# Scores in halves, projections spread over two steps, and router steps in another order, in a transformer tower with a routed expert layer

## The chip, the core and the metric

The kernel runs on one core of a Trainium2 chip. A core has five engines, each with its own queue in which instructions run in order: TensorE (PE in the rows; its weight loads are PEld), VectorE (DVE), ScalarE (ACT), GpSimd (POOL) and SyncE (SP), which only issues transfers here. They wait for each other on semaphores, all written by hand in this kernel. The metric is the device time of one execution in microseconds; lower is better.

## The reference

Sixteen sequences of 128 tokens go through an embedding, one attention layer and one layer of experts. Everything is float32.

```python
h = _L0_tok_ref(x, ...)                        # token, position and 2-d grid embeddings, layer norm
h = h + _L0_attn_ref(_layernorm(h), W_q, W_k, W_v, W_o, gamma, beta)
h = h + _L0_ffn_ref(_layernorm(h), g1, g2, W1, b1, W2, b2)

# attention, 8 heads of 16
attn = softmax(Q K^T / 4);  out = (attn V) W_o^T
y = out + x;  return layer norm of y, with gamma and beta

# experts: 8 groups of 8 experts, two groups and two experts in each are chosen
v1, i1 = top_k(xt @ g1, 2);  w1 = softmax(v1)
v2, i2 = top_k(einsum('td,gde->tge', xt, g2), 2);  w2 = softmax(v2)
h = relu(xt W1 + b1);  y = h W2 + b2           # weighted by w1 and w2, four experts for a token
```

## The kernel before

**Stages.** The embedding of all sixteen sequences comes first (to about 36 us). Then the attention runs one sequence (a "batch" in the code) at a time, a step of the loop `batch(b)` on each engine, b from 0 to 21. The router works on chunks of four sequences, in stages some steps behind: `stage(b, k)` gives the chunk whose last sequence was k steps ago. When a chunk's picks are known, GpSimd sends each token's row to the regions of its four experts in device memory, sixteen indirect transfers for a chunk (`dispatch`, L502). After the last, the expert tiles run: 128 tiles of 128 rows, with TensorE, ScalarE and VectorE, and GpSimd sending each tile's output rows (L527). Four loads, additions and stores end the kernel.

**A step of the attention.** In step b TensorE computes the first scores of sequence b+1 (`scores_for_max`, L618, four matmuls into four banks of `scores`), the context of sequence b (L645, into bank `context`), the output projection of b-1 (`out_proj`, L665, into bank `projected`), turns the negated maxima that VectorE found (L1263, two operations of two heads' pairs each; turned at L624 into bank `turned`, copied by ScalarE at L878), turns back the context (L653), computes the scores again in turned form with the maxima subtracted (`scores_turned`, L630 and L633), and turns the normalised context (L660, into `turned`). ScalarE takes the exponentials of the turned scores in two halves (L882), and VectorE divides the context by the row sums (`normed_context`, L1271 and L1273). VectorE adds the residual (L1283) and takes its statistics (L1289).

**Pairs.** Queries, keys, values and the turned inputs are made for two sequences at once, all through the one bank `projected`: `pair_turned` (L583), `pair_queries` (L589), `pair_keys` (L594, two matmuls that fill the bank), `pair_values` (L601), each copied out by ScalarE (L859, L863, L867, L873). `projected_free` makes each writer wait until the last reader is done. The tables `turned_at`, `keys_at` and `values_at` say in which step each pair's work is due.

**Norms and router.** A chunk's variances are aggregated (L1299), ScalarE guesses the inverse root by a logarithm and an exponential (`first_guess`, L914 and L917), VectorE polishes it (`polished`, L1308 to L1311), and ScalarE applies it (L923 for the attention's norm, `attention_normed`; L933 for the router's rows, `hidden_normed`, four activations). VectorE's `hidden` (L1321 to L1328) lies between the two. The router's rows are turned (L674), the logits made (L681), and VectorE picks: `first_picks` (five operations of `best`, then L1349), `second_picks` (`best` again, then the gap of the two top values and the sum of the picks), `pair_weights` (L1368 to L1370), `first_rows` (L1378, L1383) and `placing` (L1391 to L1408), which ends in the payload that GpSimd waits for. TensorE's `router_ranks` (L695 to L700) stand between the picks and `first_rows`. GpSimd's `combine_weights(c)` (L487 to L494) are needed only at the kernel's end, by the bias part.

The order on every engine is that of the code; no scheduler changes it.

## Time and profile before

| | us |
|---|---|
| median of 3 runs (lowest, highest) | 417.94 (416.78, 419.03) |
| the profiled execution | 418.39 |
| its span, first to last instruction | 416.60 |
| TensorE busy | 278.7 (67%) |
| VectorE busy | 263.4 (63%) |
| GpSimd busy | 219.7 (53%) |
| ScalarE busy | 163.7 (39%) |

The mean granted TensorE clock was 0.822 of full speed. No engine is busy throughout. The chain of work that ended last goes through TensorE for 32% of the span, VectorE 23%, time in which an engine waited for nothing that the profile shows 13%, SyncE's queue 11%, transfers 8%, GpSimd 7% and ScalarE 5%. Busy times are read by stage, since the limits differ: the attention and the router to 195 us, the last sends to 217 us, and the expert tiles behind them.

### The profile page before, as it was taken

How to read it: one execution, taken by the hardware profiler on the slowest of the kernel's cores; microseconds unless marked ns; L12 is line 12 of the kernel's file. 1: busy time of each engine (PE TensorE's matmuls, PEld its weight loads, DVE VectorE, ACT ScalarE, POOL GpSimd, SP SyncE). 2: the span in 40 equal slices, each digit the busy share in tenths (PEclk: the TensorE clock that was granted, in tenths of full speed). 3: DMA queues.
4: the chain of work that ended last, by engine and by line, in shares of the span. 5: the costliest groups of instructions: out<-in, count | busy, mean ns of one | idle time of the engine just before them, and what ended most of it. 6: DMA issues, size and time to landing. Idle time of an engine off the chain costs nothing.

```text
span 416.6 us, 9247 instructions
## 1 busy us (share of the span) xinstructions
PE 278.7 (67%) x2414; PEld 230.6 (55%) x2415; DVE 263.4 (63%) x897; ACT 163.7 (39%) x457; POOL 219.7 (53%) x271
## 2 busy tenths in 40 slices
PE   2363877877887785032003999898998989897800
PEld 1151545655655553021003989798987979886600
DVE  3999663465966967637001777687876767674137
ACT  2002344674583562230002556455654645452100
POOL 7211000010077478677780677777777777777700
PEclk9995599988988958555555999999999999998655
DMA  2699950000011011010759665553333333221077
GB/s 51 201 350 349 352 174 1 2 2 2 2 54 52 2 54 53 26 52 32 160 114 312 132 140 129 121 130 92 85 87 88 91 84 90 66 51 21 0 270 234
DMA packets 57976, 44.85 MB, mean 108 GB/s; under 512 B 9101, under 2 KB 53737, under 8 KB 57945
## 3 DMA queue, kind: packets, MB, share of 16 engines
q1 hardware_dynamic: 46168, 31.97, 28.4%
q0 software_dynamic: 6144, 8.56, 7.0%
q10 hardware_dynamic: 5632, 3.95, 3.2%
q8 instruction: 14, 0.23, 0.2%
q14 instruction: 18, 0.14, 0.1%
HBM read 30.46 MB, written 18.16 MB: 117 GB/s over the span
## 4 chain that ended last, share of the span: by engine, by line
PE 32%; DVE 23%; issue 13%; SPq 11%; DMA 8%; POOL 7%; ACT 5%; POOLq 0%; ACTq 0%; DVEq 0%
PE scores L773 4%; DVE stage_area L1263 4%; SPq L363 4%; PE routed L783 4%; POOL dispatched_rows L502 3%; PE context L783 3%; SPq L357 3%; POOL expert_outputs L527 3%; DMA stage_area<-dispatched_rows 3%; DMA expert_outputs<-stage_area 3%; DVE h L1533 2%; PE scores L766 2%; PE scores L618 2%; PE turned L773 2%; PE projected L773 2%
## 5 line engine op out<-in xcount | busy, mean ns | idle before, releaser
L527 POOL DMA_INDIRECT expert_outputs<-stage_area x128 | 125.9, 983 | 51.1 <-issue 26.9
L502 POOL DMA_INDIRECT dispatched_rows<-experts,pick_row x64 | 62.7, 980 | 49.9 <-DVE experts L1408 31.6
L1043 ACT ACTIVATE stage_area<-scores,stage_area 128x128 f32<-128x128 f32 x128 | 47.0, 367 | 70.5 <-PE scores L773 69.0
L766 PE MATMUL scores<-ident,stage_area 128*128 128x128 f32 x128 | 37.8, 295 | 37.1 <-DMA stage_area<-dispatched_rows 30.8
L1488 DVE COPY stage_area<-scores 128x128 f32<-128x128 f32 x128 | 36.1, 282 | 35.7 <-PE scores L766 35.4
L773 PE MATMUL scores<-stage_area 128*128 128x128 f32 x256 | 54.5, 295 | 0.0
L1036 ACT COPY stage_area<-experts 128x258 f32 x128 | 50.8, 398 | 8.4 <-DVE stage_area L1492 7.1
L766 PEld LDWEIGHTS scores<-ident,stage_area 128*128 128x128 f32 x128 | 18.6, 145 | 43.6 <-issue 31.1
L773 PEld LDWEIGHTS scores<-stage_area 128*128 128x128 f32 x256 | 41.3, 201 | 1.1
L783 PE MATMUL routed<-experts,stage_area 128*128 x256 | 40.2, 281 | 0.3 <-ACT stage_area L1043 0.2
L783 PE MATMUL context<-experts,stage_area 128*128 x256 | 40.0, 280 | 0.0
L474 POOL TENSOR_TENSOR h<-h,bet_a 128x512 f32<-128x512 f32 x4 | 5.4, 1344 | 58.1 <-ACT stage_area L902 58.1
L783 PEld LDWEIGHTS routed<-experts,stage_area 128*128 128x128 f32 x256 | 34.5, 195 | 0.9 <-issue 0.9
L783 PEld LDWEIGHTS context<-experts,stage_area 128*128 128x128 f32 x256 | 34.5, 196 | 0.2 <-issue 0.2
L1263 DVE TENSOR_REDUCE stage_area<-scores 128x4 f32<-128x512 f32 x32 | 20.6, 684 | 21.7 <-PE scores L618 21.6
L1499 DVE TENSOR_SCALAR stage_area<-routed,stage_area 128x128 f32<-128x128 f32 x64 | 22.4, 351 | 11.7 <-PE routed L783 10.0
L1499 DVE TENSOR_SCALAR stage_area<-context,stage_area 128x128 f32<-128x128 f32 x64 | 22.5, 351 | 11.2 <-PE context L783 10.1
L1492 DVE TENSOR_SCALAR stage_area<-turned,stage_area 128x128 f32<-128x128 f32 x64 | 22.4, 350 | 7.3 <-PE turned L773 6.5
L773 PE MATMUL turned<-stage_area 128*128 128x128 f32 x128 | 26.3, 287 | 0.0
L773 PE MATMUL projected<-stage_area 128*128 128x128 f32 x128 | 26.3, 288 | 0.0
L1492 DVE TENSOR_SCALAR stage_area<-projected,stage_area 128x128 f32<-128x128 f32 x64 | 22.4, 350 | 4.4 <-PE projected L773 3.5
L882 ACT ACTIVATE stage_area<-scores 128x512 f32<-128x512 f32 x32 | 17.3, 590 | 10.7 <-PE scores L633 10.7
(225 smaller groups left out, 527.5 us busy)
## 6 DMA issues: line engine op xcount, KB each, us to landing
experts<-in_L_ffn_W_dram SPq DMA_DIRECT2D x12, 1024.0 KB, 11.8
stage_area<-dispatched_rows SPq DMA_DIRECT2D x128, 66.0 KB, 2.0
experts<-expert_outputs SPq DMA_DIRECT2D x4, 1024.0 KB, 9.1
dispatched_rows<-pad_rows SPq DMA_DIRECT2D x57, 66.0 KB, 3.8
experts<-in_L_ffn_W_dram ACTq DMA_DIRECT2D x2, 1024.0 KB, 8.3
expert_outputs<-stage_area POOLq DMA_INDIRECT x128, 2.2
experts<-in_L_ffn_W_dram SPq DMA_DIRECT2D x2, 896.0 KB, 12.0
dispatched_rows<-experts,pick_row POOLq DMA_INDIRECT x64, 2.3
```

Of the source, the lines that this page charges most:

```text
L502: nc.gpsimd.indirect_dma_start(x_rows, bass.IndirectOffsetOnAxis(ap=pick_row[:, c % 2, q, j:j + 1], axis=0), payload[:, c % 2, q, j, :], N ...
L527: nc.gpsimd.indirect_dma_start(y_rows, bass.IndirectOffsetOnAxis(ap=x_t[:, r, D:D + 1].bitcast(U32), axis=0), y_t[:, r, :], None, bounds_c ...
L766: nc.tensor.transpose(x_bank[r % 2][:, 0:128], x_t[:, r, 0:D], ident[:]).then_inc(s("xT_t_ps"), 1)
L773: nc.tensor.matmul(h_bank[k][r % 2][:, 0:128], w1[:, k, :], xT_t[:, r % 2, :], start=True, stop=True).then_inc(s(f"h_ps{k}"), 1)
L783: ins = nc.tensor.matmul(y_bank[r % 2][:, 0:128], hT_t[:, r % 2, k, :], w2[:, k, :], start=(k == 0), stop=(k == FC - 1))
L882: nc.scalar.activation(probsT[:, b % 2, 2 * half:2 * half + 2, :, :].rearrange("p i g t -> p i (g t)"), scores[:, 2 * half:2 * half + 2, 2 ...
L1036: nc.scalar.copy(w_now[:, r % W_BUFS, :], experts[:, bass.ds(e, 1), 0:FF + FC].squeeze(1)).then_inc(s("w1_now"), 1)
L1043: nc.scalar.activation(hT_t[:, r % 2, 0, :], h_bank[0][r % 2][:, 0:128], ACT.Relu, bias=w_now[:, r % W_BUFS, FF:FF + 1]).then_inc(s("hT0"), 1)
L1263: V.tensor_reduce(neg_max[:, b % 2, 64 * half:64 * half + 64].rearrange("p (i u) -> p i u", u=32)[:, :, 0:HB], scores[:, 2 * half:2 * half ...
L1488: V.tensor_copy(xT_t[:, r % 2, :], x_bank[r % 2][:, 0:128]).then_inc(s("xT_t"), 1)
L1492: V.tensor_scalar(hT_t[:, r % 2, 1, :], h_bank[1][r % 2][:, 0:128], w_now[:, r % W_BUFS, FF + 1:FF + 2], 0.0, ALU.add, ALU.max).then_inc(s ...
L1499: V.tensor_scalar(y_t[:, r, :], y_bank[r % 2][:, 0:128], x_t[:, r, D + 1:D + 2], None, ALU.mult).then_inc(s(f"y_tile{r % 2}"), 1)
```

## The change

It has five parts.

1. The first scores are made and waited for in halves: heads' pairs 0 and 1 need only the first half of the exponentials before, and VectorE's first maximum only the first two matmuls.
2. The keys of a pair from pair 3 on are made in two steps: queries ahead of the turned scores of step 2q-3, the first half of the keys behind them, the second half of the keys ahead of the turned scores of step 2q-2. Values and the next pair's turned inputs share the bank in its two halves. The turned scores now stand ahead of the context's transposes.
3. `out_proj` writes into the bank `turned`, and the residual reads it there; the turned maximum waits for the residual. The residual stands between the two maxima.
4. The gate's weights are made on ScalarE (an exponential, a logarithm, an exponential), with one multiplication left on VectorE.
5. VectorE's router steps stand in another order, as do ScalarE's guess for the router's rows and GpSimd's weights of chunk 2.

```diff
@@ GpSimd
-                if c < RC - 1:
+                if c < RC - 2:
                     combine_weights(c)
+            combine_weights(RC - 2)
             combine_weights(RC - 1)
@@ TensorE
-            def scores_for_max(b):
-                pe.wait_ge(s("kT"), b // 2 + 1)
-                ge(pe, "probs", 2 * b)
-                for i in range(HQ):
+            def scores_for_max(b, half):
+                pe.wait_ge(s("kT"), 2 * (b // 2) + 2)
+                ge(pe, "probs", 2 * b - 1 + half)
+                for i in (2 * half, 2 * half + 1):
                     ins = nc.tensor.matmul(scores[:, i, 0:256], queries_of(b, i), keys_of(b, i), start=True, stop=True)
                 ins.then_inc(s("scores"), 1)
             def max_turned(b):
                 pe.wait_ge(s("neg_max"), 2 * b + 2)
+                ge(pe, "y", b - 1)
@@ def out_proj(b)
-                projected_free("y", b + 1)
-                nc.tensor.matmul(PB[:, 256:384], cxT[:], w_T[:, W_O, :], start=True, stop=True
+                nc.tensor.matmul(OB[:, 256:384], cxT[:], w_T[:, W_O, :], start=True, stop=True
@@ TensorE, def batch(b)
-                for q in due(keys_at, b):
-                    pair_queries(q)
-                if b != 2:
-                    for q in due(values_at, b):
-                        pair_values(q)
+                before_second_scores(b)
                 for c in stage(b, 2):
                     router_rows(c)
+                if more:
+                    scores_turned(b + 1)
                 if b < B:
                     context_back(b)
-                if more:
-                    scores_turned(b + 1)
                 for c in stage(b, 2):
                     router_logits(c)
-                for q in due(keys_at, b):
-                    pair_keys(q)
+                after_second_scores(b)
                 if b < B:
                     context_out(b)
-                if b == 2:
-                    for q in due(values_at, b):
-                        pair_values(q)
-                for q in due(turned_at, b):
-                    pair_turned(q)
@@ TensorE, ahead of the loop over steps
             pe.wait_ge(s("b1T"), 2 * FC)
-            scores_for_max(0)
+            scores_for_max(0, 0)
+            scores_for_max(0, 1)
+            projected_free(("v_heads", 1), ("xaT", 2))
             pair_values(0)
+            pair_turned(1, 256)
             max_turned(0)
-            pair_turned(1)
@@ ScalarE
             def gaps(c):
                 act.wait_ge(s("top_gap"), c + 1)
-                nc.scalar.activation(pairs_of(1, c), pairs_of(1, c), ACT.Exp).then_inc(s("gap_exp"), 1)
+                nc.scalar.activation(w1, w1, ACT.Exp).then_inc(s("gap_exp"), 1)
+                act.wait_ge(s("gap_exp"), 3 * c + 1)
+                nc.scalar.activation(w0, w1, ACT.Ln, bias=ones_ne[:, 0:1]).then_inc(s("gap_exp"), 1)
+                act.wait_ge(s("gap_exp"), 3 * c + 2)
+                nc.scalar.activation(w0, w0, ACT.Exp, scale=-1.0).then_inc(s("gap_exp"), 1)
@@ VectorE, def batch(b)
                 if b + 1 < B:
                     maxima(b + 1, 0)
+                if 0 < b <= B:
+                    residual(b - 1)
                 if b + 1 < B:
                     maxima(b + 1, 1)
                 if 0 < b <= B:
-                    residual(b - 1)
                     residual_stats(b - 1)
+                for c in stage(b, 0):
+                    attention_variances(c)
                 for c in stage(b, 4):
                     pair_weights(c)
+                    first_rows(c)
                 for c in stage(b, 1):
                     hidden(c)
-                for c in stage(b, 0):
-                    attention_variances(c)
+                for c in stage(b, 3):
+                    second_best(c)
                 if b < B:
                     normed_context(b)
                 if b == 0:
                     input_moments(3, CH, B)
+                for c in stage(b, 0):
+                    polished(c, 0, "y_moments")
                 for c in stage(b, 4):
-                    first_rows(c)
                     placing(c)
```

`before_second_scores(b)` makes the queries due in step b and the second half of the keys due in step b-1; `after_second_scores(b)` makes the first half of the keys, then values and turned inputs. Pair 2 still has all of its keys in step 2.

**TensorE, step 4.** From the first scores of sequence 5 to the turned ones, before (a row is an instruction or a run of like ones, with the semaphores it waits for):

```order
L618 MATMUL scores<-stage_area 128x256 [waits probs,kT]
L618 MATMUL scores<-stage_area 128x256 x3
L645 MATMUL context<-stage_area 32x128 [waits cx,probs,v_heads]
L645 MATMUL context<-stage_area 32x128 x7
L665 MATMUL projected<-w_T,stage_area 128x128 [waits kT,cxT]
L624 MATMUL turned<-ident,stage_area 128x128 [waits neg_max]
L601 MATMUL projected<-w_T,stage_area 128x128 [waits y]
L601 MATMUL projected<-w_T,stage_area 128x128
L653 MATMUL context<-ident,stage_area 128x128 [waits cT_heads]
L653 MATMUL context<-ident,stage_area 128x128
L630 MATMUL scores<-stage_area 128x128 [waits nmT]
L630 MATMUL scores<-stage_area 128x128 x3
```

and now:

```order
L642 MATMUL scores<-stage_area 128x256 [waits probs,kT]
L642 MATMUL scores<-stage_area 128x256
L642 MATMUL scores<-stage_area 128x256 [waits probs,kT]
L642 MATMUL scores<-stage_area 128x256
L670 MATMUL context<-stage_area 32x128 [waits cx,probs,v_heads]
L670 MATMUL context<-stage_area 32x128 x7
L689 MATMUL turned<-w_T,stage_area 128x128 [waits cxT]
L649 MATMUL turned<-ident,stage_area 128x128 [waits y,neg_max]
L592 MATMUL projected<-stage_area,w_k 128x256 [waits kT]
L655 MATMUL scores<-stage_area 128x128 [waits nmT]
L655 MATMUL scores<-stage_area 128x128 x3
```

The scores are in two pieces with a wait each, `out_proj` goes to `turned`, the turned maximum waits for the residual (`y`) too, a keys matmul stands where the values did, and the context's transposes (L653 before) are no longer ahead of the turned scores.

**ScalarE, steps 4 and 5.** From the copy of step 5's maximum to the first activation of the router's rows, before:

```order
L878 COPY stage_area<-turned 128x128 [waits nmT_ps]
L863 COPY stage_area<-projected 128x256 [waits qT_ps]
L914 ACTIVATE guess<-spread_of,eps 128x4 [waits aggregated,eps_here]
L917 ACTIVATE guess<-guess 128x4 [waits var_log]
L902 ACTIVATE stage_area<-h,xa_shift,xa_rstd 128x128 [waits y] x2
L882 ACTIVATE stage_area<-scores 128x512 [waits scoresT] x2
L894 COPY stage_area<-turned 128x128 [waits cxT_ps]
L867 COPY stage_area<-projected 128x512 [waits kT_ps]
L933 ACTIVATE experts<-h,shift,rstd_of 128x4x128 [waits router_consts,h1_moments]
```

and now (L887 is the queries' copy, L926 the inputs' norm, L906 the exponentials, L891 a keys copy, L918 the context's):

```order
L913 COPY stage_area<-context 128x256 [waits c_ps,cT_ps]
L902 COPY stage_area<-turned 128x128 [waits nmT_ps]
L887 COPY stage_area<-projected 128x256 [waits qT_ps]
L926 ACTIVATE stage_area<-h,xa_shift,xa_rstd 128x128 [waits y] x2
L906 ACTIVATE stage_area<-scores 128x512 [waits scoresT] x2
L891 COPY stage_area<-projected 128x256 [waits kT_ps]
L918 COPY stage_area<-turned 128x128 [waits cxT_ps]
L938 ACTIVATE guess<-spread_of,eps 128x4 [waits aggregated,eps_here]
L941 ACTIVATE guess<-guess 128x4 [waits var_log]
L957 ACTIVATE experts<-h,shift,rstd_of 128x4x128 [waits router_consts,h1_moments]
```

The guess (L914 and L917 before, L938 and L941 now) went from ahead of the exponentials to behind the context's copy.

**VectorE, step 16.** The router's work for chunk 2 and the norm of chunk 3, from `first_rows` before:

```order
L1378 TENSOR_TENSOR wide<-one_hot,routed 128x256 x2
L1383 TENSOR_REDUCE pair_vals<-wide 128x4x8 x2
L1391 TENSOR_TENSOR wide<-pair_vals,one_hot 128x4x32 x2
L1396 TENSOR_REDUCE pick_vals<-wide 128x4x4 x2
L1403 TENSOR_TENSOR experts<-pick_vals,pair_vals 128x4x2 x2
L1406 CAST pick_row<-pick_vals 128x16
L1408 COPY experts<-destination 128x16
L1308 SCALAR_TENSOR_TENSOR rstd_of<-spread_of,guess 128x4
L1309 SCALAR_TENSOR_TENSOR rstd_of<-rstd_of,guess 128x4
L1310 SCALAR_TENSOR_TENSOR rstd_of<-rstd_of,guess 128x4
L1311 SCALAR_TENSOR_TENSOR shift<-spread_of,rstd_of 128x4
```

and from `pair_weights` now:

```order
L1408 TENSOR_TENSOR pair_vals<-pair_vals 128x4x9
L1416 TENSOR_TENSOR wide<-one_hot,routed 128x256 x2
L1421 TENSOR_REDUCE pair_vals<-wide 128x4x8 x2
L1345 SCALAR_TENSOR_TENSOR rstd_of<-spread_of,guess 128x4
L1346 SCALAR_TENSOR_TENSOR rstd_of<-rstd_of,guess 128x4
L1347 SCALAR_TENSOR_TENSOR rstd_of<-rstd_of,guess 128x4
L1348 SCALAR_TENSOR_TENSOR shift<-spread_of,rstd_of 128x4
L1429 TENSOR_TENSOR wide<-pair_vals,one_hot 128x4x32 x2
L1434 TENSOR_REDUCE pick_vals<-wide 128x4x4 x2
L1441 TENSOR_TENSOR experts<-pick_vals,pair_vals 128x4x2 x2
L1444 CAST pick_row<-pick_vals 128x16
```

The polishing of chunk 3's norm (L1308 before, L1345 to L1348 now) stands ahead of `placing` (L1391 to L1408 before, L1429 on now), and of the three gate operations one is left.

## Rows read from the trace of the kernel before

**Rows 1.** Timeline, GpSimd: start us, us, engine line, operation, xcount, [idle before].
```profile
191.17 0.65 POOL L487 TENSOR_TENSOR combine<-one_hot,pair_vals 128x256 f32<-128x256 bf16 x1
...
195.24 1.01 POOL L502 DMA_INDIRECT dispatched_rows<-experts,pick_row  x1 [0.69 <-DVE experts L1408]
...
214.35 0.97 POOL L502 DMA_INDIRECT dispatched_rows<-experts,pick_row  x1 [0.30 <-issue]
...
230.43 1.01 POOL L527 DMA_INDIRECT expert_outputs<-stage_area  x1 [11.75 <-DVE stage_area L1499]
```

**Rows 2.** Busy us by stage: length, then each engine, TensorE clock, DMA share, GB/s.
```profile
97.34:151.13 53.79, 41.60 (x496) 29.29 (x495) 42.68 (x144) 28.06 (x78) 25.95 (x30) 0.86 0.08 26
151.13:195.24 44.11, 17.54 (x123) 11.63 (x123) 26.91 (x94) 12.88 (x30) 33.06 (x42) 0.58 0.14 43
```

**Rows 3.** Timeline of step 4, a plain step of the attention, all engines.
```profile
76.76 0.71 PE L618 MATMUL scores<-stage_area 32*128 32x256 f32 x8
...
77.53 1.29 DVE L1263 TENSOR_REDUCE stage_area<-scores 128x4 f32<-128x512 f32 x2 [2.60 <-PE scores L618]
...
77.98 0.49 PE L665 MATMUL projected<-w_T,stage_area 128*128 128x128 f32 x2
...
78.88 0.33 PE L624 MATMUL turned<-ident,stage_area 128*128 128x128 f32 x1 [0.41 <-DVE stage_area L1263]
...
79.24 0.27 ACT L878 COPY stage_area<-turned 128x128 f32<-128x128 f32 x1 [0.75 <-PE turned L624]
...
79.62 0.38 PE L653 MATMUL context<-ident,stage_area 128*128 128x128 f32 x2
...
79.93 0.50 PE L630 MATMUL scores<-stage_area 32*128 32x128 f32 x8
...
80.28 0.29 DVE L1273 TENSOR_TENSOR stage_area<-context,stage_area 128x128 f32<-128x128 f32 x1
...
81.17 1.08 ACT L882 ACTIVATE stage_area<-scores 128x512 f32<-128x512 f32 x2 [0.55 <-PE scores L633]
...
82.40 0.71 PE L618 MATMUL scores<-stage_area 32*128 32x256 f32 x8 [0.82 <-ACT stage_area L882]
```

**Rows 4.** Timeline of step 14: out_proj and the residual that waits for it.
```profile
153.30 0.80 PE L665 MATMUL projected<-w_T,stage_area 128*128 128x128 f32 x2
...
154.21 0.29 DVE L1283 TENSOR_TENSOR y<-projected,stage_area 128x128 f32<-128x128 f32 x1 [0.50 <-PE projected L665]
```

**Rows 5.** Timeline of steps 0 and 1, VectorE: moments of the inputs, next maxima.
```profile
55.42 0.17 DVE L1092 TENSOR_TENSOR nt_a<-stats 128x12 f32<-128x12 f32 x1
...
58.43 1.28 DVE L1263 TENSOR_REDUCE stage_area<-scores 128x4 f32<-128x512 f32 x2
```

**Rows 6.** Timeline of steps 5 and 6: turned scores, exponentials, hidden rows, maximum's copy.
```profile
85.62 0.50 PE L630 MATMUL scores<-stage_area 32*128 32x128 f32 x8
...
88.93 1.06 ACT L882 ACTIVATE stage_area<-scores 128x512 f32<-128x512 f32 x2
...
90.51 2.94 ACT L933 ACTIVATE experts<-h,shift,rstd_of 128x512 f32<-128x512 f32 x4
...
93.59 0.28 ACT L878 COPY stage_area<-turned 128x128 f32<-128x128 f32 x1
```

**Rows 7.** Timeline of the tail, VectorE: residual, first_rows, placing, polishing, placing again.
```profile
165.24 0.28 DVE L1283 TENSOR_TENSOR y<-projected,stage_area 128x128 f32<-128x128 f32 x1
...
167.60 0.75 DVE L1378 TENSOR_TENSOR wide<-one_hot,routed 128x256 f32<-128x256 bf16 x2 [0.62 <-PE routed L700]
...
169.17 0.49 DVE L1391 TENSOR_TENSOR wide<-pair_vals,one_hot 128x128 f32<-128x128 f32 x2
...
170.53 0.15 DVE L1308 SCALAR_TENSOR_TENSOR rstd_of<-spread_of,guess 128x4 f32<-128x4 f32 x1
...
193.37 0.63 DVE L1391 TENSOR_TENSOR wide<-pair_vals,one_hot 128x128 f32<-128x128 f32 x2
```

**Rows 8.** Timeline of step 11, VectorE beside GpSimd's combine weights.
```profile
133.97 1.67 DVE L1336 TENSOR_TENSOR rt_a<-rest,top 128x288 bf16<-128x288 f32 x1
```

More of the change, by code:

```diff
@@ L970, in batch @@
                     exps(b + 1, 1)
+                for q in due(queries_at, b):
+                    keys_copy(q, 0, last=int(q == 2))
+                    if q == 2:
+                        keys_copy(q, 1, 256)
+                values, turned = due(values_at, b), due(turned_at, b)
+                for q in turned:
+                    act.wait_ge(s("xaT_ps"), q + 1)
+                for q in values:
+                    values_copy(q)
+                for q in turned:
+                    pair_turned_copy(q)
                 if b < B:
                     cxT_copy(b)
[L973 to L979 removed]
+                for c in stage(b, 1):
+                    first_guess(c, 1)
                 for c in stage(b, 0):
@@ L1003, in _ @@
             queries_copy(1)
[L1004 removed]
+            keys_copy(1, 0, last=1)
+            keys_copy(1, 1, 256)
             for b in range(LATEST):
@@ L1437, in batch @@
                     polished(c, 1, "h1_moments")
-                for c in stage(b, 0):
-                    polished(c, 0, "y_moments")
             others_scaled()
```

119 lines of the change are left out of this document (70 added, 49 removed).

## The prediction, as it went on record

> **What bounds the kernel now.** I read the views from the end backwards: the chain of work that ended last, then GpSimd's instructions in order of time, then the steps of the attention on all engines. From 217 us on the expert tiles run as before, and nothing in the change touches them; what matters is when the last dispatched row lands. GpSimd sends chunk 3's sixteen rows without a pause, from 195.24 to the last at 214.35 [rows 1], 1.27 us each, and the expert part follows. Before the first of them it had chunk 2's combine weights, from 191.17, and then idled 0.69 us for VectorE's payload of chunk 3 [rows 1]. So two things end within 0.7 us of each other: GpSimd's queue, and VectorE's router path of chunk 3. The time is set by when chunk 3's sends start. Ahead of that lie the attention steps (one per sequence, some 5.6 to 9 us), whose last one feeds chunk 3.
>
> In the busy times by stage VectorE has 42.68 of 53.79 us between 97.34 and 151.13, and only 26.91 of 44.11 us in the tail behind it, where TensorE has 17.54 [rows 2]: the tail is a chain of latencies, the stretch before it is nearly VectorE's own.
>
> **A plain attention step, before.** Step 4 [rows 3]: scores start 76.76; VectorE's two maxima run from 77.53 for 1.29; the turned maximum 78.88; its copy 79.24; the context's transpose 79.62; turned scores 79.93; exponentials 81.17 for 1.08 (two of 0.54); next scores 82.40. That is 5.64 us.
>
> **The same step, after.** Call the start of the turned scores S. They no longer stand behind the context's transpose, so in step 4 they start where it started, 79.62 - 78.88 = 0.74, and I take 0.80 instead of 1.05 after the turned maximum: a gain of 0.25. Now the context's transpose starts behind them, at about S+1.10. Its normalisation took from 79.62 to 80.57 [rows 3], 0.95, so the context is ready at S+2.05, is turned, and only behind that, at S+2.25, can the first half of the next scores start. The exponentials' first half is done at S+1.24+0.54, which would allow S+1.93, so the split in halves gains 2.47-2.25 = 0.22 and not 0.54. A half of the scores takes TensorE 0.33 and reaches VectorE 0.44 after its start.
>
> The new wait: the residual stands between the two maxima and needs out_proj, which stands 77.98-76.76 = 1.22 behind the scores' start [rows 3]. Its result reached VectorE 0.91 after its start at the lower TensorE clock, of which 0.80 was the matmul [rows 4]; at the higher clock the matmul takes 0.49, which gives 0.6. So the residual runs at 1.82, the second maximum from 2.02 to 2.67, and the turned maximum starts 2.7 behind the first scores instead of 2.12. It waits for both, since the residual now reads the turned bank. Behind this wait on VectorE are the second maximum and everything else of the step; behind TensorE's are the turned scores. Period: 2.25+2.70+0.80 = 5.75 against 5.64, a loss of 0.1 in a step with projections in front, and up to 0.4 where none is. In steps 1 to 4 nothing else is late, so I count 0.1 to 0.4 for each.
>
> **Start.** VectorE's moments of the other twelve sequences stand behind step 0's normalised context: 55.42, and the next maximum is held until 58.43 [rows 5], so the block takes 3.0. After, that context comes 1.25 to 1.4 later, behind the turned scores, and the whole block and the next maximum with it. The prologue's two extra operations ahead of the first turned maximum (0.5) vanish in the same wait. Step 2, where keys, values and the next pair's transposes follow each other through one bank, gains about 0.9 back, because two of the copies overlap. Carried step by step: first maxima of step 1 1.3 late, scores of batch 6 (82.40) late by **+1.1**.
>
> **Steps 5, 9, 13, where the guess moves.** Before, the exponentials of step 5 waited on ScalarE behind the guess: S at 85.62, start 88.93, where 86.86 was possible [rows 6], so 2.07 lost. After, the guess stands behind the exponentials and the context copy. But VectorE's polishing needs the guess and stands ahead of the next step's maxima, and the hidden rows' four activations need the polishing. That gives S+4.75 for their start, where before they started at 90.51, S+4.89; and they hold the copy of the next maximum until 93.59 [rows 6]. So most of the 2.07 is not kept. TensorE's work that stood between that copy and S is shorter, which is worth about 1.0. With the same working the lag of S behind the old trace is, for steps 5 to 14: +1.4, +0.5, +0.45, +0.55, +0.35, +1.1, +1.3, +0.65, +0.35, +1.1. In the even steps of a chunk's logits the values and transposes are now ahead of the context's output, a loss of 0.8, and in steps 7 and 11 the second best's first five operations fill time in which VectorE waited, a gain of 0.6 to 1.2. I end with **+1.1** at the last batch's turned scores, and with bounds of -1.5 and +3.
>
> **Tail.** In step 15 the second best now stands ahead of the last context (2.2 us of VectorE), which costs another 0.25: the last residual comes at 166.6 for 165.24, and chunk 2's ranks at 168.8 for 167.60 [rows 7]. Then first_rows (1.57), and now chunk 3's polishing before chunk 2's placing: before, it waited from 169.17 to 170.53 [rows 7], so 1.36 is gained. Polishing ends 171.2 instead of 171.3. From there to chunk 3's payload nothing is reordered: 23.8 us, less the 0.14 by which an operation of placing ran longer beside the combine weights (0.63 at 193.37 for 0.49 at 169.17) [rows 7]. The gate's three small VectorE operations become one and two activations: here they lie under the ranks (167.60), so they are worth nothing. Chunk 3's sends start at 194.95 for 195.24.
>
> The Trainium skill (SBUF — State Buffer, SBUF: two separate sides) says that a VectorE operation with two SBUF inputs and a GpSimd operation lock each other out for a whole instruction. The row shows 0.14; by the rule up to one GpSimd operation, 0.75, might be saved, and the sum would be -0.9 and not -0.3.
>
> **GpSimd.** Chunk 2's weights (3.4 us, 191.17 to 194.55) leave the queue ahead of chunk 3. Chunk 2's payload comes at 172.8, since placing is now behind polishing; its sixteen sends end at 193.1. That is earlier than 194.95, so the 3.4 us buy nothing by themselves: VectorE is late next. They cost nothing either: two blocks of 3.4 from 215 end at 222, ahead of the first output row at 230.43 [rows 1]. Without that cover they would cost 3.4.
>
> **Sum.** +1.1 (attention) +0.25 (last context) -0.15 (rounding through the ranks) -1.36 -0.14 = -0.3. The profiled execution took 418.39 (span 416.60), so 418.1; the median of the runs before is 417.94, 0.45 lower, so **417.6**.
>
> **Rivals.**
> *A, the attention comes out ahead.* For it: the 2.07 of step 5 [rows 6], the maxima that may start half a score earlier, and VectorE's short waits filled. Against: the residual's wait and the moments. It decides if the lag at the last batch is below -0.7. With -1.5, chunk 3's path gains 2.9 and chunk 2's sends end at 190.5, so GpSimd no longer binds: 415.0. If the lag is only zero, 1.4 is gained: 416.5, still a tie. Chance of a gain over 0.5%: 0.29.
> *B, the residual's wait is paid in every step.* The second maximum stands behind out_proj in fifteen steps. If the order of the transposes gives back nothing in the steps where TensorE's clock is at its lower level, each keeps 0.2 to 0.4 and the lag reaches +3.5: 420.0 and above, 420.5 as its middle. It decides from that lag of +3.5 at the last batch, which the tail's 1.4 no longer brings within 2.1. Chance 0.23.
> *C, contention.* Chunk 0's weights on GpSimd lay beside a VectorE operation that took 1.67 [rows 8] where its like takes 0.46. The weights now fall on other operations; if none is hit, 1.2 less, else the same. This lies inside the range and is part of the tie.
> *D, chunk 3 waited for GpSimd alone.* Then leaving out the 3.4 would be the whole effect. The idle 0.69 [rows 1] speaks against it.
>
> **How the numbers follow.** Tie (-2.1 to +2.1 us, C and D within it) 0.48, A 0.29, B 0.23. A difference under 0.5%, 2.1 us, is about what a measurement of this kernel cannot tell from none. The range takes the tie, and A and B to a little beyond their middles (415.0 and 420.5): 414.6 to 420.8.
>
> **What would show it.** Right: the second maximum waits for the residual, about 0.7 idle in plain steps; the first maximum of step 1 at 59.7; the exponentials of step 5 about 1.24 behind S, and the hidden rows' activations still some 4.8 behind S; polishing of chunk 3 directly behind first_rows; GpSimd idle about 1.8 ahead of chunk 3's sends, which start near 195; the weights of chunks 2 and 3 behind them. Wrong: sends of chunk 3 before 193 or after 197, no wait between the maxima, or an expert part that is not 200 us.

## The result, and the profile after

The changed kernel takes 421.95 us (median; 421.15 to 424.28), the kernel before 417.76 us beside it: ratio 1.0108, 95% interval 1.0059 to 1.0157. The prediction was 417.6 with a range of 414.6 to 420.8: it is wrong, and the time lies above the range. The profiled execution of the changed kernel took 421.15 us (span 419.4), that of before 418.39 (416.6), so of the 4.2 us between the medians the two traces show 2.8. Medians here are of all executions of a kernel; ratios and intervals leave out the slow ones, over 1.5% above the fastest of the same kernel.

Lines have moved: L642 is now the scores, L649 the turned maximum, L655 and L658 the turned scores, L1300 the maxima, L1320 the residual, L906 the exponentials, L957 the hidden rows, L1446 the payload's last step. Times of before are in the groups of rows above.

The timeline of GpSimd of the changed kernel:

```profile
197.80 0.97 POOL L502 DMA_INDIRECT dispatched_rows<-experts,pick_row  x1 [1.83 <-DVE experts L1446]
...
217.86 0.65 POOL L487 TENSOR_TENSOR combine<-one_hot,pair_vals 128x256 f32<-128x256 bf16 x1
...
233.07 1.01 POOL L528 DMA_INDIRECT expert_outputs<-stage_area  x1 [8.39 <-DVE stage_area L1540]
```

Chunk 3's sends start at 197.80 where they started at 195.24 [rows 1], and the first output row is 2.64 later: the expert part is the same. GpSimd idles 1.83 ahead of them (1.8 was expected), and the weights of chunks 2 and 3 lie hidden behind. So the place is as predicted and the time is not: VectorE's payload comes 2.6 us late, and not 0.3 early, and the sends start behind the 197 that the prediction named as a sign of being wrong.

Where that came from is seen at the starts of the scores of each batch (before and after, us): batch 2 57.33 and 55.73, batch 3 63.05 and 64.45, batch 4 71.06 and 75.44, batch 6 82.40 and 87.09, batch 9 106.42 and 108.44, batch 11 121.01 and 122.14, batch 15 151.13 and 152.15. Six us are lost in two steps, and over half is won back later. These are the two steps in the timeline of TensorE, changed kernel:

```profile
55.73 0.74 PE L642 MATMUL scores<-stage_area 32*128 32x256 f32 x8
...
59.88 0.48 PE L649 MATMUL turned<-ident,stage_area 128*128 128x128 f32 x1 [2.41 <-DVE stage_area L1300]
60.72 0.81 PE L655 MATMUL scores<-stage_area 32*128 32x128 f32 x8 [0.35 <-ACT stage_area L902]
...
64.45 1.24 PE L642 MATMUL scores<-stage_area 32*128 32x256 f32 x8
...
68.41 0.47 PE L649 MATMUL turned<-ident,stage_area 128*128 128x128 f32 x1 [0.98 <-DVE stage_area L1300]
...
75.44 0.71 PE L642 MATMUL scores<-stage_area 32*128 32x256 f32 x8
```

and what held them, on VectorE:

```profile
55.34 0.17 DVE L1129 TENSOR_TENSOR nt_a<-stats 128x12 f32<-128x12 f32 x1
...
58.35 0.68 DVE L1300 TENSOR_REDUCE stage_area<-scores 128x4 f32<-128x512 f32 x1
58.95 0.28 DVE L1320 TENSOR_TENSOR y<-turned,stage_area 128x128 f32<-128x128 f32 x1
```

The scores of batch 2 came 1.6 us earlier than before, the moments of the other sequences did not (55.34 for 55.42 [rows 5]), and so TensorE idled 2.41 us. Nearly all of the 1.6 is an accident of this execution, in which TensorE had its higher clock already at the scores of batch 1 (50.53; 0.71 us for the eight, 1.24 in the kernel before). When the changed kernel ran again (build a_same below), the scores of batch 2 (57.24) and the moments (56.84) were both 1.5 us later, and TensorE idled 2.40: the idle time comes from the order, the moments now standing right ahead of these scores. Behind it every matmul is longer: eight scores 1.24 us where a plain step has 0.71. The busy times by stage (length, engines, TensorE's granted clock, DMA share, GB/s) say what it is. Before, then after:

```profile
58.00:74.00 16.00, 11.96 (x163) 8.10 (x161) 6.68 (x19) 7.81 (x21) 1.26 (x1) 1.00 0.01 3
```

```profile
58.00:74.00 16.00, 12.32 (x105) 8.35 (x105) 4.73 (x15) 5.84 (x15) 1.26 (x1) 0.57 0.01 2
...
74.00:90.00 16.00, 12.39 (x171) 8.32 (x172) 7.32 (x25) 9.59 (x29) 0.00 (x0) 1.00 0.01 3
```

Nearly the same busy time, but 105 matmuls and not 163: the granted clock was 0.57 on average, that is, mostly 1.2 GHz in place of 2.4. A step is a chain in which each engine waits for the one before it, and there the whole of a longer matmul counts.

The tail's stage answers to rows 2:

```profile
101.55:152.15 50.60, 39.93 (x496) 27.26 (x495) 39.48 (x135) 29.30 (x82) 25.29 (x28) 0.89 0.08 27
152.15:197.80 45.65, 20.13 (x124) 13.65 (x123) 26.55 (x94) 14.55 (x36) 30.94 (x35) 0.50 0.13 44
```

The tail has 0.50 where it had 0.58. From the last turned scores (157.43) to chunk 2's first picks (161.87) it takes 4.44 us; before it took 2.56 (155.52 to 158.08). Its first eight logits:

```profile
159.94 1.82 PE L705 MATMUL routed<-g,xfT 128*128 128x72 f32 x8
```

A plain step (maxima, residual, turned maximum, exponentials, changed kernel):

```profile
81.26 0.74 PE L642 MATMUL scores<-stage_area 32*128 32x256 f32 x8
82.00 0.69 DVE L1300 TENSOR_REDUCE stage_area<-scores 128x4 f32<-128x512 f32 x1 [1.06 <-PE scores L642]
83.03 0.29 DVE L1320 TENSOR_TENSOR y<-turned,stage_area 128x128 f32<-128x128 f32 x1 [0.33 <-PE turned L689]
83.24 0.68 DVE L1300 TENSOR_REDUCE stage_area<-scores 128x4 f32<-128x512 f32 x1
83.97 0.33 PE L649 MATMUL turned<-ident,stage_area 128*128 128x128 f32 x1 [0.98 <-DVE stage_area L1300]
84.67 0.50 PE L655 MATMUL scores<-stage_area 32*128 32x128 f32 x8
85.91 1.09 ACT L906 ACTIVATE stage_area<-scores 128x512 f32<-128x512 f32 x2 [0.33 <-PE scores L658]
87.09 0.74 PE L642 MATMUL scores<-stage_area 32*128 32x256 f32 x8
```

The turned maximum is 2.71 behind the scores (2.7 was predicted), the turned scores 0.70 behind that (0.80), the next scores 2.42 behind those (2.25), the step 5.83 (5.75). One term inside was wrong and cost nothing here: the first maximum starts 0.74 behind the scores and not 0.44, so half of the scores reaches VectorE hardly before all of them did (0.77 [rows 3]), and VectorE idles 0.33 ahead of the residual and not 0.7.

### The profile page after: what moved, and what is told of

It is laid out like the page before. It is cut to its first block, busy times and chain, and to the rows that moved or that the text cites. A ratio compares the mean times of both kernels' runs of the same rounds, so it can differ in the third digit from the quotient of the medians.

```text
span 419.4 us, 9273 instructions
## 1 busy us (share of the span) xinstructions
PE 276.8 (66%) x2414; PEld 227.3 (54%) x2415; DVE 260.2 (62%) x889; ACT 166.7 (40%) x473; POOL 220.1 (52%) x271
## 4 chain that ended last, share of the span: by engine, by line
PE 31%; DVE 16%; issue 12%; SPq 10%; POOL 8%; DMA 7%; ACT 4%; POOLq 0%; DVEq 0%; ACTq 0%
POOL expert_outputs L528 5%; SPq L363 4%; PE scores L797 3%; POOL dispatched_rows L502 3%; SPq L357 3%; PE context L807 3%; PE routed L807 3%; PE scores L655 3%; DMA stage_area<-dispatched_rows 3%; DMA expert_outputs<-stage_area 3%; DVE h L1574 2%; DVE stage_area L1300 2%; PE scores L790 2%; PE scores L658 2%; ACT experts L957 2%
## 5 line engine op out<-in xcount | busy, mean ns | idle before, releaser
L1300 DVE TENSOR_REDUCE stage_area<-scores 128x4 f32<-128x512 f32 x32 | 21.7, 683 | 9.5 <-PE scores L642 9.5
L906 ACT ACTIVATE stage_area<-scores 128x512 f32<-128x512 f32 x32 | 17.4, 594 | 13.9 <-PE scores L658 13.9
```

What stands on the lines that cost most here:

```text
L906: nc.scalar.activation(probsT[:, b % 2, 2 * half:2 * half + 2, :, :].rearrange("p i g t -> p i (g t)"), scores[:, 2 * half:2 * half + 2, 2 ...
L1300: V.tensor_reduce(neg_max[:, b % 2, 64 * half:64 * half + 64].rearrange("p (i u) -> p i u", u=32)[:, :, 0:HB], scores[:, 2 * half:2 * half ...
```

## The experiments

Two theories. **T**: the loss is the clock in steps 1 to 3, and again from 148 us on. **R**: the residual's wait between the maxima is paid in every step. Below, "time" is the median, and the ratio is to the kernel before on the same chip.

### The clock in the first steps

Moments ahead of the normalised context:

```diff
+                if b == 0:
+                    input_moments(3, CH, B)
                 if b < B:
                     normed_context(b)
-                if b == 0:
-                    input_moments(3, CH, B)
```

> The changed kernel with one thing moved: VectorE's moments of the other twelve sequences stand ahead of step 0's normalised context, where VectorE idled 2.32 us, and not behind it. Theory T (clock): the loss came from TensorE idling 2.41 us ahead of the turned maximum at 59.88, after which it ran at the lower clock from 60 to 74; without that idle time it stays at 2.4 GHz, scores of batch 4 (75.44, 4.4 late) come back to within 1.5 us of the old trace's 71.06, and the whole is 2.5 to 4.3 us shorter than the changed kernel: 417.7 to 419.5. Theory R (residual's wait in every step): only the 1.3 us by which the moments themselves came late is saved, much of it absorbed; 420.6 to 422.

Transposes whose result nobody reads, called fills from here on:

```diff
+            def keep_busy(n, bank):
+                for i in range(n):
+                    nc.tensor.transpose(bank[:, 384:512], ident[:], ident[:])
...
+                if b == 1:
+                    keep_busy(12, RB)
                 if more:
                     max_turned(b + 1)
```

> The changed kernel plus twelve transposes of the identity into the router's bank (nobody reads them there, and it is free until step 5) on TensorE, ahead of the turned maximum of step 1, so in its 2.41 us of idle time. No wait and no order changes for anybody else, so only the clock can. Theory T: granted clock 1.0 from 60 to 74 where it was 0.5, turned scores of batch 2 in 1.2 instead of 2.15 us, 2 to 4 us shorter: 418 to 420. Theory R: nothing gained, 421.5 to 422.5.

The residual behind both maxima:

```diff
-                if 0 < b <= B:
-                    residual(b - 1)
                 if b + 1 < B:
                     maxima(b + 1, 1)
                 if 0 < b <= B:
+                    residual(b - 1)
                     residual_stats(b - 1)
```

> The changed kernel with the residual behind both maxima again (the turned bank still makes the turned maximum wait for it). Theory R: the turned maximum follows the first scores by 2.4 to 2.5 instead of 2.71 us, in about fifteen steps, 3 us or more come back: 418.5 to 419.5. Theory T: the wait is worth 0.2 in a plain step and is mostly taken up by other waits, and the low clock in steps 1 to 3 stays: 421 to 422.

Fills in steps 14 and 15 (`keep_busy(6, PB)` and `keep_busy(5, PB)` in the same place, behind a wait for the last values):

> The changed kernel plus six transposes of the identity into the projections' bank (done with by then) in step 14's idle time of TensorE (1.44 us ahead of 147.73) and five in step 15's (1.05 us ahead of 156.17). Theory T: the granted clock stays at 1.0 from 148 into the 160s, the last turned scores, logits and contexts run at 2.4 GHz, 1.5 to 2.5 us shorter than the changed kernel: 419.5 to 420.5. Theory R: no gain, 421.5 to 423, slower by what the extra transposes hold up.

Measured: moments 418.14 us (1.0017, 0.998 to 1.0053); fills of step 1 420.10 (1.0044, 1.0013 to 1.0075); residual 422.33 (1.0075, 1.0034 to 1.0116); fills of steps 14 and 15 421.37 (1.006, 1.003 to 1.009). Twelve fills that change no order and no wait gave back some 2 us by the medians. Timeline of TensorE with them:

```profile
57.23 0.74 PE L646 MATMUL scores<-stage_area 32*128 32x256 f32 x8
...
58.80 1.47 PE L603 MATMUL routed<-ident 128*128 128x128 f32 x12
61.38 0.33 PE L653 MATMUL turned<-ident,stage_area 128*128 128x128 f32 x1 [1.11 <-DVE stage_area L1306]
...
72.15 0.71 PE L646 MATMUL scores<-stage_area 32*128 32x256 f32 x8
```

From the scores of batch 2 to those of batch 4 it is 14.92 us, where the changed kernel took 19.71 (55.73 to 75.44), and the granted clock is 1.00 from 58 to 74. The residual did what R asks: the turned maximum follows the scores by 2.38 (76.36 to 78.74), and two steps took 5.53 and 5.47. In the time nothing is seen of it: 1.0075 lies beside the 1.0108 of the changed kernel, within both intervals. R forecast 418.5 to 419.5 and falls as the main cause; a small gain is not ruled out. The fills of steps 14 and 15 missed: the clock fell behind the 1.44 us in which TensorE idles in step 13, ahead of both.

Does the clock fall because of the idle time? Two more kernels, told of below (c_fill and c_secondbest), had the moments early and nothing else changed up to step 7. With a_moments they are three executions with the same instructions there; timelines of TensorE, first a_moments, then c_secondbest, which c_fill matches within 0.1 us up to batch 6:

```profile
57.76 0.71 PE L642 MATMUL scores<-stage_area 32*128 32x256 f32 x8
...
60.44 0.33 PE L649 MATMUL turned<-ident,stage_area 128*128 128x128 f32 x1 [0.98 <-DVE stage_area L1300]
61.13 0.50 PE L655 MATMUL scores<-stage_area 32*128 32x128 f32 x8 [0.35 <-ACT stage_area L902]
...
71.22 0.71 PE L642 MATMUL scores<-stage_area 32*128 32x256 f32 x8
```

```profile
57.84 0.71 PE L642 MATMUL scores<-stage_area 32*128 32x256 f32 x8
60.53 0.47 PE L649 MATMUL turned<-ident,stage_area 128*128 128x128 f32 x1 [0.98 <-DVE stage_area L1300]
61.36 0.81 PE L655 MATMUL scores<-stage_area 32*128 32x128 f32 x8 [0.35 <-ACT stage_area L902]
```

Up to 60.5 the starts agree within 0.1 us, with the same 0.98 idle. (The clock had risen a little earlier in the second: its sixteen context matmuls of step 0 took 0.90 us, 1.08 in the first. Whether that bears on the fall is open.) Then one has the higher clock, and its scores of batch 4 at 71.22; the other has the lower, and them at 76.02. **4.8 us is what the clock alone costs in steps 1 to 3**, the same as with the twelve fills and without, and for equal instructions it falls in one execution and not in the next. It fell here behind 0.98 us of idle time, so 2.41 us are not needed for it. So T became T': the kernel sets how likely a fall is, not whether it comes. The granted clock from 58 to 74 us, in all profiles of this study, one for each build:

| builds | profiles | granted clock, 58 to 74 us |
|---|---|---|
| before, and variants of it (two with fills) | 5 | 1.00, 1.00, 1.00, 1.00, 0.89 |
| changed (one with the residual behind the maxima), moments late and no fills in steps 0 to 3 | 4 | 0.57, 0.68, 0.58, 0.61 |
| changed, moments early | 4 | 1.00, 1.00, 0.57, 0.57 |
| changed, fills in step 1 or steps 0 to 3, moments late or early | 6 | 1.00, 1.00, 1.00, 0.96, 1.00, 1.00 |

Four of four against none of six is a clear difference; two of four with the moments early is too few to place between them.

> The changed kernel once more, unedited, so that it stands on one chip beside the next three and its spread is known. Theory T': in step 1 TensorE idles 2.41 us; what the clock then does in 60 to 74 differs between executions of the same instructions (two executions with the moments early have the same instruction times up to 58 us, one kept 2.4 GHz and had the scores of batch 4 at 71.22, one fell to 1.2 GHz and had them at 76.02), and the changed kernel falls in most of them: median 421 to 422.5, with mean granted clocks of 0.81 to 0.82. Rival: the 421.95 was chance, the median is that of before within 1 us.

> The changed kernel with the moments ahead of step 0's normalised context and 4, 8, 6 and 6 transposes of the identity into the router's bank ahead of the turned maxima of steps 0 to 3. Theory T': the clock never falls in 54 to 74, scores of batch 4 at 71 to 72.5 in the profile, and the executions at 420 and above that the moments alone still had (4 of 12) are gone; median 416.5 to 418. Rival: the fall has nothing to do with TensorE's idle time; median and spread as with the moments alone, 418 and more.

Measured: the changed kernel again 423.10 us (1.0144, 1.0105 to 1.0183), mean clocks 0.805 to 0.816. Moments and fills 417.66 (1.0005, 0.9975 to 1.0034), two of twelve executions above 420, against three of twelve with the moments alone (a fourth took 419.61). T' has it in the fills' direction; beside the moments alone the fills' own gain is inside the error.

### The tail

The kernel before with the tail's part (polishing and first_rows ahead of placing, weights last), and with the weights' move alone:

> The kernel before with the tail's part of the change alone: VectorE's step takes the attention's variances, the gate and first_rows, then the polishing of the new chunk and only then the placing; both last combine weights stand behind chunk 3's sends. Theory: chunk 3's polishing no longer waits 1.36 us behind chunk 2's placing, nothing else moves, so the sends of chunk 3 come 1.3 to 1.6 us earlier relative to the last residual than the 30.0 us of before (165.24 to 195.24), and the time is 416.4 to 416.8. Rival: chunk 2's sends, later by the polishing and first_rows, become the bound, and nothing is gained: 417.5 to 418.5.

> The kernel before with chunk 2's combine weights behind chunk 3's sends, nothing else. Theory: GpSimd's queue and VectorE's path tied within 0.69 us, so VectorE is late next and at most 0.15 us is gained (an operation of placing no longer beside GpSimd's): sends at the last residual + 29.8 to 30.0, 417.7 to 418.0. Rival D (chunk 3 waited for GpSimd alone): the whole 3.4 us, 414.5.

Measured: 418.61 us (1.0033, 0.9986 to 1.0079) and 417.58 (0.9991, 0.9965 to 1.0017). For the tail's part the time tells nothing and the trace does: from the last residual (168.85) to chunk 3's first send (197.36) it takes 28.51 where it took 30.00 [rows 1, 7]. The 1.5 us of the prediction are there. In that execution the residual itself was late by 3.6. Of that 2.2 were there by batch 4, where the edit has no instruction yet: the clock rose later (scores of batch 2 at 58.93 for 57.33) and was down again from 60 to 64 us. The other 1.4 came from step 7 on, where the edit has some, and is not taken apart. The weights' move gave nothing:

```profile
195.32 0.96 POOL L502 DMA_INDIRECT dispatched_rows<-experts,pick_row  x1 [3.93 <-DVE experts L1409]
```

GpSimd idles 3.93 in place of working 3.4 and idling 0.69, and the sends start at 195.32 for 195.24: rival D falls.

### The last steps, and the best version

Fills from step 13 on, with the moments early:

```diff
+                keep_busy({13: 10, 14: 10, 15: 8, 16: 16, 19: 24}.get(b, 0), PB)
+                if b == 16:
+                    pe.wait_ge(s("y_moments"), RC)
+                    keep_busy(16, PB)
+                    pe.wait_ge(s("h1_here"), RC)
+                    keep_busy(12, PB)
                 if more:
                     max_turned(b + 1)
...
                 after_second_scores(b)
+                if b == 15:
+                    keep_busy(16, PB)
```

> The changed kernel with the moments ahead of step 0's normalised context (as in the earlier run) and transposes of the identity into the projections' bank on TensorE wherever it idles from step 13 on: 10, 10 and 8 ahead of the turned maxima or in their place in steps 13 to 15, 16 ahead of the last context's transpose, 16, 16 and 12 between chunk 2's ranks and chunk 3's rows (each group behind a wait on work that runs just then), 24 ahead of chunk 3's ranks. Theory T (the clock is what the last steps and the router's chunk 3 pay for): granted clock 1.0 through most of 148 to 190 where it was 0.5, router rows, logits and ranks of chunk 3 in about half their 0.45, 1.95 and 2.2 us, chunk 3's sends 2.5 to 4 us earlier than with the moments alone, 414 to 416. Rival: VectorE and ScalarE hide it or the extra transposes hold work up: 417.5 to 419.

Moments early, and in step 15 the second best behind the normalised context:

> The changed kernel with the moments ahead of step 0's normalised context and, in step 15 only, the second best's five operations behind the last normalised context as before the change. Theory: the last residual follows the turned scores of batch 15 by 2.2 us less than with them ahead (in the changed kernel 157.43 to 169.84, 12.4 us; expected 10.2), of which chunk 2's ranks and placing give some back to GpSimd's queue; 416.5 to 417.5. Rival: the second best was hidden under the context's own chain, 418.1 as with the moments alone.

Moments early, all fills (those above, and 4, 8, 6, 6 in steps 0 to 3), residual behind the maxima:

> All that helped, together: the moments early, the fills of steps 0 to 3, those from step 13 on, and the residual behind both maxima. Theory T': what the fills of the last steps gave (1.0 to 1.5 us) adds to what those of the first steps give; the plain step is 5.5 instead of 5.8 us, worth 0.3 in some ten steps of which other waits take a part; 413 to 415.5, faster than the kernel before. Rival: the steps are bound by VectorE and nothing of the residual's place is kept: 415.5 to 417.

Measured: 416.75 us (0.9917, 0.987 to 0.9965), 419.48 (1.0024, 0.9985 to 1.0063) and **412.48 (0.9842, 0.9801 to 0.9883)**, faster than both kernels. In the first and the third the clock is 1.00 from 148 to 162, and in the first, last turned scores to first picks is 2.51 again (157.00 to 159.51). Of three later builds with the same fills two have 0.87 and 0.76 there, so fills do not hold it every time. The second best's place is worth little: first picks to last residual took 7.55 for 7.97, because the residual stands behind it on VectorE either way, and the time shows nothing. In the best one, chunk 3's part on TensorE (rows, logits, ranks):

```profile
174.29 0.30 PE L702 MATMUL routed<-ident,experts 128*128 128x128 f32 x1 [2.22 <-ACT experts L970]
...
177.41 1.95 PE L709 MATMUL routed<-g,xfT 128*128 128x72 f32 x8 [0.77 <-ACT xfT L976]
...
185.54 0.78 PE L723 MATMUL routed<-base,ident 128*128 128x320 f32 x2 [1.12 <-issue]
```

The clock is up for the rows and ranks (0.78 for the two where the changed kernel has 1.41), not for the logits (1.95). With the same fills the first of the three builds had 1.40 for the ranks, so there it was not up for them. My expectation that it would be up most of the time was too high.

### The guess

Both guesses ahead of the exponentials, as before the change, with the moments early:

> The changed kernel with the moments early, and with both guesses ahead of the exponentials as before the change. Prediction's step: of the 2.07 us that the exponentials of step 5 waited for the guess most was given back, because the polishing waits for the guess and the hidden rows for the polishing (4.51 us behind the turned scores in the changed kernel): the hidden rows start 4.5 to 4.9 behind the turned scores here too, and the time is 418 to 419. Rival A: each of three guesses costs about 2 us, 421 or more.

Measured: 423.58 us (1.0148, 1.0109 to 1.0187), 5.4 us above the same kernel with the guess moved. ScalarE:

```profile
86.95 0.30 ACT L938 ACTIVATE guess<-spread_of,eps 128x4 f32<-128x4 f32 x1 [1.70 <-DVE spread_of L1335]
...
88.16 1.06 ACT L906 ACTIVATE stage_area<-scores 128x512 f32<-128x512 f32 x2
...
89.53 2.94 ACT L957 ACTIVATE experts<-h,shift,rstd_of 128x512 f32<-128x512 f32 x4
...
97.03 1.09 ACT L906 ACTIVATE stage_area<-scores 128x512 f32<-128x512 f32 x2 [1.19 <-PE scores L658]
```

The hidden rows start 4.76 behind the turned scores (84.77), against 4.51 with the guess moved: so far the prediction's step holds. But the next scores start 4.11 behind them and not 2.81, and TensorE, idle meanwhile, is at the lower clock from 89 to 97. From exponentials to exponentials, steps 4 to 6, it is 16.86 us (80.17 to 97.03) against 13.76 (81.68 to 95.44). My expectation and the prediction are wrong, and the rival (2 us a guess) has the time right. Its mechanism is shown in part: 1.3 of the 3.1 us are the next scores' wait for the late exponentials, and the rest came in a step at the lower clock. What a guess costs where the clock stays up is not told apart.

### What the change is worth once the clock is helped

> The kernel before with transposes of the identity on TensorE where it idles and a bank is free: 4, 8, 6, 6 in steps 0 to 3, 10 in step 14, 12 ahead of the last context's transpose, 16, 16, 12 between chunk 2's ranks and chunk 3's rows, 24 ahead of chunk 3's ranks (step 13 has no free bank here). Theory F (the change's parts are worth something once the clock is held): before holds the clock in 54 to 90 by itself, so only the fills from step 14 on help, 1 to 2 us: 416 to 417. Rival: the fills were all there was, the kernel before gains as much as the changed one: 412 to 414.

> The changed kernel with the moments early and all fills, the residual between the maxima as the change has it (c_best without its fourth edit). If the residual's place costs 0.3 us in a plain step at the higher clock, a third to a half of 15 x 0.3 is seen at the end: 414 to 415.5 against 412.48. If other waits take it up (as in the changed kernel, where undoing it gave nothing): 412 to 413.5.

> All that helped together (c_best), but chunk 2's combine weights back between chunk 2's and chunk 3's sends. There the sends of chunk 2 end 0.80 us ahead of chunk 3's payload, so 3.4 us of weights in between put chunk 3's sends 2.6 us later: 415. Prediction's step (the move buys nothing by itself): 412.5.

> The kernel before with the fills of steps 0 to 3, of step 14, and of the router's chunk 3 (16, 16, 12 and 24), without the twelve ahead of the last context's transpose. Theory F: the steps up to 90 us run at the higher clock anyway and gain nothing, chunk 3's rows, logits and ranks gain 1 to 2 us where the clock stays up: 416.5 to 418. Rival: with this mistake mended the kernel before gains as much as the changed one: 413 to 414.5.

> The change as it is (moments behind step 0's normalised context) with all fills. If the moments cost only through the clock, the fills make good for them: 413 to 414.5. If they also cost by being late (the turned maximum of step 1 waits for them, 1.2 us later than with the moments early): 414.5 to 416.

| build | median us | ratio, interval |
|---|---|---|
| before, all fills that have a bank | 419.44 | 1.0035, 0.9998 to 1.0072 |
| before, the same without the twelve of step 15 | 418.50 | 1.0012, 0.9982 to 1.0042 |
| change, all fills | 416.39 | 0.9954, 0.992 to 0.9989 |
| change, all fills, moments early | 413.43 | 0.9861, 0.9802 to 0.992 |
| the same, residual behind the maxima | 412.48 | 0.9842, 0.9801 to 0.9883 |
| the same, chunk 2's weights back in place | 414.31 | 0.9815, 0.9748 to 0.9881 |

The kernel before gains nothing from fills; the change with them is faster than it. In the first build of before the twelve fills of step 15 ran at the lower clock, took 2.82 us and held the last context's transpose to 165.26, when its input was ready at 163.35. It has no free bank in step 13, and in step 15 only behind the residual, so how much it would gain with the same fills as the change is open. The moments' place is worth some 3 us even with the fills, with intervals that just touch. The residual's place is not told apart. With the weights back in place chunk 3's sends start at 192.72 for 190.03, 2.7 later as expected, and their trace ends 3.5 us later (414.1 for 410.6). The ratios do not show it: that traced execution took 416.55 us, and three of the other five 408.96 to 412.50. That disagreement stays open.

## Why the prediction was wrong

The step that failed is **Start**, the lag carried into batch 6: +1.1 was predicted, +4.69 was measured. The moments were seen, their three us and the wait too. What was not asked is what TensorE does in that wait: it idles 2.41 us in a stretch where the old trace has the clock up from 54 to 90, and mostly loses it until 74. The two profiles with the moments late and the clock held have +1.41 (83.81, twelve fills) and +1.78 (84.18, all fills): the mechanism without the clock was about right.

The second step that failed is in **Tail**: "the last residual comes at 166.6". It came at 169.84. Of the 3.2 us, 0.8 is the larger lag (1.9 for 1.1 at the last turned scores), 1.9 is turned scores, logits and context at the lower clock, shown by the fills of steps 13 to 15, and 0.5 the rest of the last step. In c_fill and c_best, with their fills, last turned scores to last residual took 10.29 and 9.98 us, for 12.41 in the changed kernel and 9.72 before: the predicted 0.25 of loss is about right there.

The third, **Steps 5, 9, 13**: no gain over the middle was predicted (+1.1 in and +1.1 out); measured is a gain of 3.7 (+4.69 at batch 6, +1.02 at batch 15). The prediction said that most of the 2.07 of step 5 is not kept, since the hidden rows are late either way. They are (S+4.51), but the next scores do not wait for them: they start at S+2.81 (93.32) where they started at S+4.51 (90.13), 1.7 earlier. With the moments early and the guess back in its place (c_guess) there is no gain over the middle (the lag goes from -1.04 to +1.80; with the guess moved, from +0.47 to -4.45), though part of that is the clock in the steps behind.

So the errors of Start (+3.6) and of the middle (-3.7 at the scores of batch 15, -2.8 at its turned scores) mostly cancel, which is luck. The sum of the prediction, in measured terms, is +1.9 (attention, +1.1 predicted), +2.7 (last turned scores to last residual, +0.25) and -2.0 (last residual to chunk 3's sends, -1.5, with -0.15 for the ranks): +2.6 for -0.3. Most of the miss in the sends' start stands in the second term, and that is mostly the clock again.

Right: the plain step within 0.1 (its terms within 0.2, but for the first maximum), the exponentials of step 5 at S+1.24, the hidden rows' wait within 0.3, the 1.36 + 0.14 of the tail's reordering (28.51 for 30.00, and 27.96 in the changed kernel, 169.84 to 197.80), the 1.8 idle of GpSimd, and that leaving out the weights in the kernel before buys nothing. In the changed kernel, and in the best one, it does buy something, against the prediction: GpSimd idles 1.8 or 0.8 us where 3.4 us of weights would stand, so with them the sends would start some 1.6 or 2.6 later. Placing beside no combine weights took 0.49 again, 0.14 less: the expected gain of the row. The Trainium skill (SBUF — State Buffer, SBUF: two separate sides) says that of a VectorE operation with two SBUF inputs and a GpSimd operation that reads SBUF, the one that starts first holds their shared ports for its whole instruction and the other is blocked. By that rule up to GpSimd's longest row there, 0.72 us, could have been saved, an estimate; here it was 0.14.

Of the rivals, B named the right side of the time and a wrong cause: its lag of +3.5 at the last batch came out as +1.9, and the plain step lost 0.2 (5.83 for 5.64), which is no more than the prediction had. A did not come about in the changed kernel; with the moments early its lag is there in the traced execution of 415.09 us (scores of batch 15 at 146.68, that is -4.45), and the median of 418.14 is still a tie. C (contention) moved from place to place and is not told apart in the sum. No rival was "TensorE's clock falls", though the rows by stage with 0.86 and 0.58 [rows 2] showed that it moves in this kernel.

## What to carry to other kernels

Where an edit makes one engine's chain shorter but not the work that it waits for, ask what the engine does in the wait. Where TensorE runs small matmuls in a chain of latencies, an idle stretch of 2 us can cost more behind it than in it (2.41 us idle here, and 4.8 us behind), so read the granted clock beside every wait that an edit opens, and give it a rival of its own. A few transposes into a free bank test this without moving anything else, but they must end before the wait does at the lower clock too.

## What was not expected of the hardware

- The same instructions, started within 0.1 us of each other up to 60.5 us, then ran at 2.4 or at 1.2 GHz from one execution to the next; two steps on, at the scores of batch 4, they were 4.8 us apart. With the moments early, the eight executions with a mean clock of 0.822 or more took 415.1 to 418.9 us, the four with 0.816 or less 419.6 and more.
- A VectorE operation on 36 elements took 1.72 us, for 0.20 at its plainest, beside GpSimd's combine weights (before with all fills). It lasted through three of their operations (165.81 to 167.22):

```profile
165.56 1.72 DVE L1378 TENSOR_TENSOR pair_vals<-top 128x36 f32<-128x36 f32 x1
165.81 0.64 POOL L487 TENSOR_TENSOR combine<-one_hot,pair_vals 128x256 f32<-128x256 bf16 x1
```
